# V projection token by token in the layer-norm stage; K and Q projections as one stage of ten 512-column blocks

**Profiler page.** How to read it: one execution, slowest core, us unless ns; L and a number is a source line. 1 busy time by engine, 2 the same in 40 slices (tenths; PEclk the granted TensorE clock), 3 DMA queues, 4 the chain that set the end, 5 groups by cost and what they waited for, 6 DMA issues and landing times.

```text
span 7871.3 us, 51076 instructions; the slowest of 8 cores (7807.8 to 7871.3 us)
## 1 busy us (share of the span) xinstructions
PE 4131.7 (52%) x18347; PEld 1819.9 (23%) x18688; DVE 2400.3 (30%) x2458; ACT 1604.5 (20%) x1427; POOL 1043.7 (13%) x590
## 2 busy tenths in 40 slices
PE   1157555523337777888576299600000013865957
PEld 1123222201112222333232144200000002432423
DVE  5614333465441001444454200122223321111011
ACT  1100000022225665111111300033333331000000
POOL 0000000001110000111222000034443331000000
PEclk9998777766669998899888699655555556987978
DMA  2211222365671001666687721022222224677666
GB/s 81 59 51 40 69 69 69 87 266 196 206 232 34 23 22 38 210 215 211 185 243 235 246 67 57 35 84 65 64 64 64 64 66 113 141 182 181 146 176 149
DMA packets 380349, 945.67 MB, mean 120 GB/s; under 512 B 49860, under 2 KB 279364, under 8 KB 347076
## 3 DMA queue, kind: packets, MB, share of 16 engines
q1 hardware_dynamic: 315528, 707.47, 31.1%
q0 software_dynamic: 64576, 234.92, 9.7%
HBM read 707.44 MB, written 234.88 MB: 120 GB/s over the span
## 4 chain that ended last, share of the span: by engine, by line
PE 44%; DMA 17%; DVE 15%; ACT 8%; issue 4%; POOLq 4%; POOL 4%; ACTq 2%; DVEq 1%; SPq 1%; another core or an unknown queue 1%
PE pM L1172 11%; PE pF L832 7%; PE pO L925 6%; DMA wstg<-wkvq 4%; POOLq L1095 4%; POOL ab L1096 4%; DMA w1b<-w1t_sc 3%; PE pAV L718 3%; PE pA L629 3%; PE pB L629 3%; PE pZ L724 3%; DMA w2t_sc<-tern 2%; DMA qbuf<-q_sc 2%; PE pS L703 2%; DVE tern L456 2%
## 5 line engine op out<-in xcount | busy, mean ns | idle before, releaser
L832 PE MATMUL pF<-w1b,xq1b 128*128 128x512 bf16 x4014 | 912.5, 388 | 302.3 <-DMA w1b<-w1t_sc 263.7
L1172 PE MATMUL pM<-x2q,w2b 128*128 128x512 bf16 x4008 | 895.5, 382 | 103.0 <-DMA w2b<-w2t_sc 98.3
L986 PE MATMUL pT<-identb,xqt 128*128 128x128 bf16 x1024 | 128.9, 298 | 1365.5 <-DVE xqt L1045 1336.8
L762 ACT ACTIVATE Pp<-pS 128x1024 bf16<-128x1024 f32 x544 | 549.5, 1021 | 896.1 <-DVE pS L741 448.3
L718 PE MATMUL pAV<-Pp,v_km 128*128 128x512 bf16 x1067 | 355.8, 416 | 479.3 <-ACT Pp L762 330.6
L832 PEld LDWEIGHTS pF<-w1b,xq1b 128*128 128x128 bf16 x4096 | 405.6, 99 | 810.3 <-issue 348.5
L1172 PEld LDWEIGHTS pM<-x2q,w2b 128*128 128x128 bf16 x4096 | 399.3, 98 | 575.4 <-issue 110.2
L925 PE MATMUL pO<-woutb,abuf 128*128 128x512 bf16 x2007 | 442.6, 381 | 155.5 <-DMA abuf<-at_sc 153.2
L703 PE MATMUL pS<-qbuf,k_fm 128*128 128x512 bf16 x1061 | 349.0, 422 | 235.1 <-DMA qbuf<-q_sc 233.4
L986 PEld LDWEIGHTS pT<-identb,xqt 128*128 128x128 bf16 x1024 | 89.1, 127 | 1406.6 <-issue 1398.0
L629 PE MATMUL pA<-xn_fm,wres 128*128 128x512 bf16 x1004 | 232.5, 388 | 309.4 <-ACT wres L615 308.4
(11 more groups left out here) (164 smaller groups left out, 4215.0 us busy)
## 6 DMA issues: line engine op xcount, KB each, us to landing
wch<-w1T SPq DMA_DIRECT2D x32, 4096.0 KB, 16.0
wch<-w2T SPq DMA_DIRECT2D x128, 1024.0 KB, 6.6
h_sc<-hsil POOLq DMA_DIRECT2D x256, 256.0 KB, 4.7
hbF<-h_sc SPq DMA_DIRECT2D x16, 4096.0 KB, 14.1
wstg<-wkvq SPq DMA_DIRECT2D x96, 512.0 KB, 3.8
w1t_sc<-tern POOLq DMA_DIRECT2D x16, 2048.0 KB, 24.5
w1b<-w1t_sc SPq DMA_DIRECT2D x16, 2048.0 KB, 16.2
w2t_sc<-tern POOLq DMA_DIRECT2D x64, 512.0 KB, 9.3
```

The lines of the kernel that those rows point to most:

```text
L762: s.activation(Pp[g % 2][:], pS[g % 2][:], AF.Exp, scale=SC_ATT).then_inc(S("f_exp"), 1)
L832: ins = t.matmul(pF[u % 2][:], xq1b[:, dc * T + qt * 128: dc * T + (qt + 1) * 128], w1b[ob % 2][:, dc * 512:(dc + 1) * 512], start=(dc == ...
L1172: ins = t.matmul(pM[w % 2][:], w2b[w % 2][:, oc * 128:(oc + 1) * 128], x2q[:, oc * 512:(oc + 1) * 512], start=(oc == 0), stop=(oc == NOC - 1))
```

**Timings so far.**

| what | value |
|---|---|
| time, median of 3 runs | 7911.17 us (7875.19 to 7968.62) |
| profiled execution: its time / span of its slowest core | 7872.83 us / 7871.3 us |
| TensorE matmul busy | 4131.7 us (52% of the span), 18347 records |
| VectorE busy | 2400.3 us (30%) |
| ScalarE busy | 1604.5 us (20%) |
| GpSimd busy | 1043.7 us (13%) |
| DMA | 945.67 MB, mean 120 GB/s |

**Task.**

```python
def reference(u, W_in, W_out, w1, b1, ln_g, ln_b, w2, b2):   # per sequence
    xn = _layernorm(u)                       # (x - mean) / sqrt(var + eps)
    z  = einsum('bse...->', xn, W_in)        # only these columns are used:
    v  = z[..., 4096:5120]                   #  8 heads of 128
    k  = z[..., 5120:6144]                   #  8 heads of 128
    q  = z[..., 6144:10240]                  # 32 heads of 128
    q, k = rope(q), rope(k)
    s  = causal_softmax_attention(q, repeat(k, 4), repeat(v, 4)) @ W_out.T
    h  = silu(bitlinear158(xn, w1, b1))      # activations to 8 bits, weights -1/0/1
    h  = layer_norm(gelu(h), ln_g, ln_b)
    return u + s * silu(bitlinear158(h, w2, b2))
```

**Change tried.** Stage A now also holds the V projection. The V weights are loaded and cast to bf16 while the first three token tiles are normalised; from the fourth tile on, TensorE multiplies the transposed tile of three tiles earlier with them, with the tokens as the output's partitions, so V comes out token-major and needs no turn. Mean and variance come from `bn_stats`; the work of a tile is split anew (ScalarE makes the bf16 copy, the scaling for the quantisation, the copies of the turned layer-norm and the copies of V; VectorE the rest); the order within a tile is software-pipelined, with three input buffers and two statistics columns. Stages KV and Q become one stage P: 80 units of 32 matmuls in ten blocks of 512 weight columns (two of K, eight of Q), with two weight buffers, three staging buffers, and four PSUM buffers. The rotary tables are loaded at the start of P, ahead of the weights. Both weight arrays are laid out on the host so that a piece of 512 KB is read as 128 rows of 4 KB. There is one barrier less; the later stages are unchanged. The diff, cut to its core:

```diff
     def A_sync(s):
+        def xload(i):
+            if i >= 3:
+                s.wait_ge(S("a_q"), i - 2)
+            s.dma_start(out=xld[i % 3][:], in_=x_h[i * 128:(i + 1) * 128, :]
+                        ).then_inc(S(f"a_x{i % 3}"), 16)
+        def wload(n):
+            if n >= 2:
+                s.wait_ge(S("a_cast"), n - 1)
+            s.dma_start(out=wstg[n % 2][:], in_=wv_h[:, n * 1024:(n + 1) * 1024]
+                        ).then_inc(S(f"a_w{n % 2}"), 16)
+        xload(0)
+        s.dma_start(out=identf[:], in_=id_h[:, :]).then_inc(S("ident_ld"), 16)
+        xload(1)
+        wload(0)
+        wload(1)
+        xload(2)
+        for n in range(2, ND):
+            wload(n)
         s.dma_start(out=tri2[:], in_=tri_h[:, :]).then_inc(S("const_ld"), 16)
-        s.dma_start(out=cosT[:], in_=cos_h[:, :]).then_inc(S("const_ld"), 16)
-        s.dma_start(out=ssT[:], in_=sin_h[:, :]).then_inc(S("const_ld"), 16)
+        for i in range(3, NT):
+            xload(i)
...
     def A_vec(v):
+        def stats(i):
+            c, bu = cols(i), xld[i % 3]
+            v.wait_ge(S(f"a_x{i % 3}"), 16 * (i // 3 + 1))
+            for k in range(4):
+                v.bn_stats(bnst[:, 6 * k:6 * k + 6], bu[:, 512 * k:512 * (k + 1)])
+            v.drain()
+            b0 = 12 * (i % 2)
+            v.bn_aggr(stc[:, b0:b0 + 2], bnst[:])
+            v.drain()
+            v.tensor_scalar_add(c(VEPS), c(VAR), EPS).then_inc(S("a_var"), 1)
+        def turned_q(i):
+            v.wait_ge(S("a_st"), 16 * i)
+            for g in range(2):
+                v.wait_ge(S("a_tq"), 2 * i + g + 1)
+                v.tensor_copy(xq_v[:, g * 8:(g + 1) * 8, :], pTq[g][:]...
+                ).then_inc(S("a_eq"), 1)
...
         for i in range(NT):
-            v.reduce_sum(c(SU), bu[:], AX.X)
-            ...
-            v.tensor_scalar(xn32[:], bu[:], c(MU), c(INV), ALU.subtract, ALU.mult)
-            v.tensor_copy(xnbf[:], xn32[:])
-            v.reduce_max(c(MX), xn32[:], AX.X, apply_absolute_value=True)
+            v.wait_ge(S("a_inv"), i + 1)
+            v.tensor_scalar(bu[:], bu[:], c(MU), c(INV), ALU.subtract, ALU.mult)
+            ...
+            v.tensor_scalar_add(c(M2E), c(M2E), EPS).then_inc(S("a_xn"), 1)
+            v.reduce_max(c(MX), bu[:], AX.X, apply_absolute_value=True)
...
-            v.tensor_scalar_mul(tq32[:], xn32[:], c(QS))
-            v.wait_ge(S("a_tq"), 4 * i)
-            v.tensor_scalar(xqbf[:], tq32[:], MAGIC, MAGIC, ALU.add,
+            v.tensor_scalar_mul(c(QS), c(QS), 127.0).then_inc(S("a_qs"), 1)
+            if i + 1 < NT:
+                stats(i + 1)
+            if i >= 1:
+                turned_q(i - 1)
+            v.wait_ge(S("a_tqs"), i + 1)
+            v.tensor_scalar(xqbf[:], bu[:], MAGIC, MAGIC, ALU.add,
                             ALU.subtract).then_inc(S("a_q"), 1)
-            for g in range(4):
-                v.wait_ge(S("a_tn"), 4 * i + g + 1)
-                v.tensor_copy(xn_v[:, g * 4:(g + 1) * 4, ...], pT[:]...)
...
     def A_act(s):
         for i in range(NT):
-            s.activation(trashA[:], bu[:], AF.Square, accum_out=c(SQ))
...
+            s.copy(xnbf[i % 2][:], bu[:]).then_inc(S("a_bf"), 1)
+            s.wait_ge(S("a_qs"), i + 1)
+            s.mul(bu[:], bu[:], c(QS)).then_inc(S("a_tqs"), 1)
+            if i >= 1:
+                turned_x(i - 1)          # 2 copies pTx -> xn_fm, 128x1024
+            for k in range(6):
+                if n < ND:
+                    cast(n)              # wstg -> wv, 128x1024
+                    n += 1
+            if i >= 4:
+                v_out(i - 4)             # 2 copies pV -> v_km, 128x512
...
     def A_pe(t):
         for i in range(NT):
+            # 16 transposes of xnbf[i % 2] into pTx[0..1]
+            if i >= 1:
+                turn_q(i - 1)            # 16 transposes of xqbf into pTq[0..1]
+            if i >= 3:
+                proj_v(i - 3)
+        turn_q(NT - 1)
+        for i in range(NT - 3, NT):
+            proj_v(i)
+        # proj_v(i):
+            if i == 0:
+                t.wait_ge(S("a_cast"), ND)
+            t.wait_ge(S("a_en"), 2 * (i + 1))
+            for k in range(2):
+                u = 2 * i + k
+                if u >= 4:
+                    t.wait_ge(S("a_vev"), u - 3)
+                for dc in range(ND):
+                    ins = t.matmul(pV[u % 4][:],
+                                   xn_fm[:, dc * T + i * 128:dc * T + (i + 1) * 128],
+                                   wv[:, dc * 1024 + k * 512:dc * 1024 + (k + 1) * 512],
+                                   start=(dc == 0), stop=(dc == ND - 1))
+                ins.then_inc(S("a_vmm"), 1)
...
+    def P_sync(s):
+        s.dma_start(out=cosT[:], in_=cos_h[:, :]).then_inc(S("rope_ld"), 16)
+        s.dma_start(out=ssT[:], in_=sin_h[:, :]).then_inc(S("rope_ld"), 16)
+        for n in range(80):
+            b, k = n // 8, n % 8
+            if n >= 3:
+                s.wait_ge(S("p_cast"), n - 2)
+            s.dma_start(out=wst2[n % 3][:], in_=wkq_h[b, :, k * 1024:(k + 1) * 1024]
+                        ).then_inc(S(f"p_w{n % 3}"), 16)
+    def P_act(s):
+        for n in range(80):
+            b, k = n // 8, n % 8
+            s.wait_ge(S(f"p_w{n % 3}"), 16 * (n // 3 + 1))
+            if b >= 2:
+                s.wait_ge(S("p_mm"), 8 * (b - 1))
+            s.copy(wpr[b % 2][:, k * 1024:(k + 1) * 1024], wst2[n % 3][:]
+                   ).then_inc(S("p_cast"), 1)
+    def P_pe(t):
+        for u in range(80):
+            b, h, tb = u // 8, (u % 8) // 2, u % 2
+            if u % 8 == 0:
+                t.wait_ge(S("p_cast"), 8 * (b + 1))
+            if u >= 4:
+                t.wait_ge(S("p_rope"), u - 3)
+            for dc in range(ND):
+                for nb in range(2):
+                    ins = t.matmul(
+                        pPr[u % 4][:, nb * 512:(nb + 1) * 512],
+                        wpr[b % 2][:, dc * 512 + h * 128:dc * 512 + (h + 1) * 128],
+                        xn_fm[:, dc * T + tb * 1024 + nb * 512:
+                              dc * T + tb * 1024 + (nb + 1) * 512],
+                        start=(dc == 0), stop=(dc == ND - 1))
+            ins.then_inc(S("p_mm"), 1)
+    # P_vec, P_pool: rotary embedding and store of a unit as in stage Q
-    KV_sync ... Q_pool
```

More of the change, by code:

```diff
@@ L20 @@
 NOB, NOC = 16, 64
-(SU, SQ, MU, EX2, MU2, VAR, VEPS, LNV, INV, I2, MX2, M2E, LNM, RST,
- MX, QS, RM) = range(17)
+(MU, VAR, VEPS, LNV, INV, I2, M2E, LNM, RST, MX, QS, RM) = range(12)
 (ASUM, ASQ, MU2c, EX2c, VARc, VEPSc, LNc, INVc, SQ2, EXRc, LNRc,
@@ L39, in build_nc @@
     x_h = inp("x", [T, D])
-    wkvq_h = inp("wkvq", [D, 6144])
+    wv_h = inp("wv", [128, ND * 1024])
+    wkq_h = inp("wkq", [10, 128, ND * 512])
     wout_h = inp("woutT", [4096, D])
@@ L95, in build_nc @@
     wacc = sb(ctx, "wacc", [128, 8], F32)
+    kv_ctx = ExitStack()
+    v_km = sb(kv_ctx, "v_km", [128, NKV * T], BF16, side="right")
     xn_ctx = ExitStack()
     xn_fm = sb(xn_ctx, "xn_fm", [128, ND * T], BF16)
-    rope_ctx = ExitStack()
-    cosT = sb(rope_ctx, "cosT_sb", [128, T], F32)
-    ssT = sb(rope_ctx, "ssT_sb", [128, T], F32)
     pa = ExitStack()
-    xld = [sb(pa, f"xld{j}", [128, D], F32) for j in range(2)]
-    xn32 = sb(pa, "xn32", [128, D], F32)
-    tq32 = sb(pa, "tq32", [128, D], F32)
@@ L107, in build_nc @@
-    xnbf = sb(pa, "xnbf", [128, D], BF16)
+    wv = sb(pa, "wv_sb", [128, ND * 1024], BF16)
+    xld = [sb(pa, f"xld{j}", [128, D], F32) for j in range(3)]
+    xnbf = [sb(pa, f"xnbf{j}", [128, D], BF16) for j in range(2)]
     xqbf = sb(pa, "xqbf", [128, D], BF16)
     xqst = sb(pa, "xqst", [128, D], BF16)
[L110 to L113, removed]
+    wstg = [sb(pa, f"wstg{j}", [128, 1024], F32) for j in range(2)]
@@ L114, in build_nc @@
+    bnst = sb(pa, "bnst", [128, 24], F32)
+    stc = sb(pa, "stc", [128, 2 * 12], F32)
+    pTx = [pst(pa, f"pTx{j}", [128, 1024], BF16) for j in range(2)]
+    pTq = [pst(pa, f"pTq{j}", [128, 1024], BF16) for j in range(2)]
+    pV = [pst(pa, f"pV{j}", [128, 512], F32) for j in range(4)]
     pa.close()
-    kv_ctx = ExitStack()
     k_fm = sb(kv_ctx, "k_fm", [128, NKV * T], BF16, side="right")
-    v_km = sb(kv_ctx, "v_km", [128, NKV * T], BF16, side="right")
-    p1 = ExitStack()
-    wres = sb(p1, "wres1", [128, 16 * 1024], BF16)
@@ L122, in build_nc @@
[L122 to L128, removed]
-    p2 = ExitStack()
[L131 to L134, removed]
+    p2 = ExitStack()
@@ L135, in build_nc @@
+    wpr = [sb(p2, f"wpr{j}", [128, ND * 512], BF16) for j in range(2)]
+    cosT = sb(p2, "cosT_sb", [128, T], F32)
+    ssT = sb(p2, "ssT_sb", [128, T], F32)
+    wst2 = [sb(p2, f"wst2{j}", [128, 1024], F32) for j in range(3)]
+    a32 = sb(p2, "a32", [128, 1024], F32)
+    b32 = sb(p2, "b32", [128, 1024], F32)
     qstg = [sb(p2, f"qstg{j}", [128, 1024], BF16) for j in range(2)]
-    pAB2 = [pst(p2, f"p{j}2", [128, 1024], F32) for j in "AB"]
```

(225 more changed lines are left out.)

148 lines of the change are left out of this document (39 added, 109 removed).

**After the run.** Run time went down by 8.7%.

The changed kernel took 7206.61 us (median of 3 runs, 7195.43 to 7207.38) against 7911.17 us before: a ratio of 0.9126, 95% interval 0.9073 to 0.9179. Its profiled execution has a span of 7204.7 us on the slowest core, 666.6 us less than the 7871.3 us of before.

What follows compares the result with a forecast made beforehand. Order, not an engine, bounds the changed stages: A 261 us (65 + 166 + 30) plus P 601 replace 1540, saving 678 from 7911, so 7233; predicted 7235 us, range 7150 to 7350.

Steps and rivals of the forecast that it cites:

- K and Q: Stage P: opening about 36 us, 80 units of 6.9 us unbroken in 553, 12 for last rotary and store: 601 us.
- The step that carried it: Stage P: eight weight pieces land well within a block's 55 us, so the 80 units run without a break.
- V inside stage A: Stage A, per tile: TensorE keeps 4.5 us of transposes and gains 6.9 us of V matmuls, 11.4 us.
- The tile's time: Stage A: VectorE about 10.4 us, ScalarE about 8, TensorE 11.4, near balance; 12.8 us per tile with hand-overs.
- The opening and the end of stage A: Stage A: first three tiles wait about 65 us for weights and input; last three V tiles and copies take 30.
- The feared case: TensorE's clock falls to half over the unbroken run: P 1154 us, A about 430, time 7955; slower given 0.01.

**Why the prediction was right.**

The forecast was 7235 us in a range of 7150 to 7350; the kernel took 7206.61. The main cause is as forecast: waits of TensorE were taken away, not work. TensorE's matmul busy time over the whole span is 4138.6 us against 4131.7 before, while the span fell by 666.6 us. Of these, 328 us come from the K and Q projections, where five waits for weights (347 us in sum) became one of 28.5, and 328 from the layer-norm stage and the V projection, which together end at 299 us instead of 627.

**K and Q: right, and to the size.** The forecast replaced the alternation of loads and matmuls by one opening wait of about 36 us, 80 units of 6.9 us in 553 us, and 12 us at the end. Measured: 28.5, 555 and 9.8; the opening was shorter because its loads ran at 249 GB/s and not at the 180 of the forecast. The step that carried it, that eight weight pieces come in within the matmuls of a block, was shown by taking away one half at a time. With one weight buffer in place of two, the matmuls of this stage took 707 us instead of 554, and 175 of the 328 us were left. With two weight buffers but a single staging buffer, about as slow to load as the old Q stage, they still ran without a gap and only the opening grew, by 16.5 us: 311 of the 328 were left. So the second weight buffer alone is enough for nearly all of the gain, and quicker loading alone, with three of a block's eight pieces staged beforehand, for about half of it; the forecast did not tell the two apart, and what the other changes would give with neither was not measured. The Trainium skill says in one line to double-buffer and overlap DMA with compute (Trainium Kernel Development and Optimization, section Best Practices); this trace agrees, and puts 153 us on it here.

**V inside stage A: right.** The forecast held that 6.9 us of V matmuls a tile would fit beside 4.5 us of transposes. With all V matmuls moved behind the loop, a tile took 14.4 us instead of 14.2, and 112 us of V matmuls stood behind it: in the loop those of 13 tiles had cost nothing. That kernel also divides the 328 us saved, since its stage A ends at 389 us, between the 627 of before and the 299 of the changed kernel. About 90 us come from the V matmuls under the tile loop. The tile loop without V took 277 us instead of 414, which is 137; the load of the V weights no longer stands by itself, which is 49; and the V matmuls took 112 us without turns instead of 164 with them, which is 52.

No run takes the 137 us apart. VectorE's busy time of a tile fell from 14.7 to 10.6 us and the period of a tile from 24.4 to 14.2, so the larger part is waits that went; which of the changes of order removed them is not shown. Some of V's cost is still there: in the 42 us at the end of the stage, and in its first 81 us, which wait for V weights, where three tiles at 14.2 us would take 43 (an estimate from the period).

**The tile's time: mis-sized.** The forecast took 12.8 us a tile, from busy times of about 10.4 us for VectorE and 11.4 for TensorE "with hand-overs"; it measured 14.2. VectorE's busy time was right (131.56 us in 12.4 tiles, 10.6 each), and TensorE's was lower than forecast (122.83 us, 9.9 each); what was missing was the ring of waits. In one period of the changed kernel the chain of waits (start, us, what; DVEq is VectorE's sequencer, standing there while the engine finishes a pass) runs:

```profile
184.00 1.55 DVEq L281
185.55 1.78 DVE xld L278
...
187.86 0.62 DVE stc L285
...
188.52 1.57 DVEq L287
...
191.07 0.16 DVE stc L297
...
191.31 0.04 ACT xld L357
...
191.60 1.62 issue
193.22 1.92 ACT xn_fm L319 x2
...
195.27 1.01 PE pTx L409 x8
196.28 0.21 PE pTq L379 x2
```

From 184.00 to 191.2 us VectorE rounds the tile before (1.22 us, inside the first line), normalises this one, takes its maximum and forms its quantisation scale; ScalarE waits for that scale, scales the tile for 2.0 us (L357, which the chain shows as "issue" up to 193.22), and only then copies the turned layer-norm of the tile before. Those copies free the PSUM buffers for which TensorE's transposes wait, and behind the transposes wait VectorE's copy, the rounding and the next normalisation. The copies have nothing to do with the scale; they merely stand behind it in ScalarE's order. With the copies put ahead of the scaling, a tile took 11.3 us and stage A 259 us instead of 299; the total did not show these 40 us: in the run profiled, of 7238.76 us, a later stage took longer. The Trainium skill says that the same gap repeating on the engine that should be saturated can mean that there is not enough SBUF or PSUM for the next tile (Perfetto Trace Analysis, section Optimization Strategy). This trace agrees in so far as TensorE's 3.5 us a tile were a wait for a PSUM buffer; it came free sooner by a change of order, without another buffer.

**The opening and the end of stage A: too short.** For the first three tiles the forecast had 65 us, at 180 GB/s for 11 MB. The rate was right (179 GB/s up to 81 us), but the fourth tile's input was left out: it stands behind all the weights in the queue, goes out at 70.15 us, takes 11 us, and its normalisation starts at 86.65. At the other end 30 us were forecast and 42 measured. Stage A came to 299 us instead of 261, and stage P to 593 instead of 601: 892 against 862. That the total still came out 28 us below the forecast is luck. The two stages saved 655.6 us and not 678, 22 less; but the 678 had been subtracted from the median, 7911.17 us, while the trace they were read from had taken 7872.83, 38 less, and the stages behind took 11 us less.

**The clock.** The feared case was that TensorE's clock falls to half in an unbroken run. It held 1.00, the 2.4 GHz level, through the 555 us of matmuls, on all eight cores of the profiled execution. It was lower where TensorE waited: 0.53 in the 28.5 us in front of them, and 0.52 to 0.54 in the five waits for K and Q weights of before.

**What to carry to other kernels.**

When a stage alternates between loading weights and multiplying with them, size the gain by TensorE's idle time between the rounds; once a block's loads take less time than its matmuls (here 40 us against 55 with a single staging buffer), a second weight buffer removes all of them but the first. An engine's idle time in a stage of dependent hand-overs can take in other work for nothing, as it took in 13 of the 16 V tiles here, but the stage's own period must be read from the ring of waits, not from busy times: here all three engines had slack (in the 176 us of the loop VectorE was busy for 132, TensorE for 123 and ScalarE for 87), and one wait in ScalarE's queue, placed ahead of copies that did not need it, held a tile at 14.2 us where 11.3 were to be had. Check first which waits stand in an in-order queue ahead of work that releases another engine's buffer.

**What the runs showed of the hardware.**

The granted clock in the tile loop differed with what TensorE had to do between the transposes: 0.82 to 0.87 on the eight cores with the V matmuls inside the loop, 0.55 to 0.68 with the V matmuls behind it (TensorE busy for 43 of 178 us, idle about 11 us in front of each tile's transposes), 0.90 to 0.93 with ScalarE's copies put ahead. The same 128x128 transpose of the layer-norm took 312 ns (median) with the V matmuls behind the loop and 219 with the copies ahead. The tile's time hardly depended on it, 14.4 us at 0.55 against 14.2 at 0.87.

The 1.00 that the rows give for stage A of before cannot be read as full speed. TensorE was busy there for only 72 of 414 us, in short groups of four transposes, and these took 312 ns (median, 200 to 400 us; none under 262), as at 0.55 above; the turns of V in the same kernel, also 128x128, took 218 ns in the stretch to which the row gives 0.97. The view gives 1.00 where the trace has no record that says otherwise, and on core 4, from which the rows are, its first value below 1.00 lies between 490 and 495 us. So the old stage A ran at the 1.2 GHz level by its durations, and so did the first 81 us of the changed kernel (1.00 in the row, 314 ns a transpose). A granted clock at the start of a trace is to be checked against durations.

The same normalisation pass of VectorE (128x2048 f32) took 1.35 us in the kernel before and in the first three tiles of the changed one, where VectorE had been idle before it, and 1.87 us or a little more in the later tiles, where it follows the rounding pass at once. There GpSimd's issue of a store (1.16 to 1.36 us) also begins up to 0.5 us ahead of the pass and runs beside it. Which of the two makes it longer was not tested.
